# Sparse feed-forward: a block's rows and weights are requested together, results are loaded ahead of the stores

**Trace summary.** One profiled execution on the slowest core, in us unless ns is written; L12 is line 12 of the kernel. 1 busy time (PEld: TensorE's weight loads), 2 busy tenths in 40 slices (PEclk: granted clock), 3 DMA queues, 4 the chain that ended last, 5 costly groups with the idle time before them and its releaser, 6 DMA issues. The chain is left out here.

```text
span 2343.9 us, 44511 instructions
## 1 busy us (share of the span) xinstructions
PE 1759.1 (75%) x14195; PEld 1455.7 (62%) x14195; DVE 1366.8 (58%) x2994; ACT 1095.1 (47%) x1820; POOL 1066.5 (46%) x1400
## 2 busy tenths in 40 slices
PE   5999999999999999999999455565555555555530
PEld 4888888888888888888887344444443443344420
DVE  7777777778787878777777244452222222222244
ACT  2555555555555555555555243343332332233333
POOL 3455555555454646464646366641222222222254
PEclk9999999999999999999999677887676667666775
DMA  2222222222222222222222445442222222222224
GB/s 45 66 61 67 60 67 60 67 61 63 64 62 66 60 67 60 67 60 67 60 67 50 124 133 167 137 155 76 78 82 105 81 81 85 99 81 81 91 83 134
DMA packets 131670, 190.15 MB, mean 81 GB/s; under 512 B 17973, under 2 KB 77287, under 8 KB 125594
## 3 DMA queue, kind: packets, MB, share of 16 engines
q1 hardware_dynamic: 122522, 172.51, 26.8%
q0 software_dynamic: 9088, 16.94, 2.2%
HBM read 86.17 MB, written 37.92 MB: 53 GB/s over the span
## 5 line engine op out<-in xcount | busy, mean ns | idle before, releaser
L288 POOL TENSOR_SCALAR_AFFINE_SELECT probs<-probs 128x256 f32<-128x256 f32 (+1 forms) x768 | 369.8, 500 | 519.2 <-ACT probs L372 512.3
L372 ACT ACTIVATE probs<-bank 128x512 f32<-128x512 f32 x768 | 451.2, 597 | 163.6 <-PE bank L653 159.0
L505 DVE TENSOR_REDUCE maxima<-bank 128x2 f32<-128x512 f32 (+1 forms) x768 | 480.6, 684 | 20.6 <-PE bank L640 15.3
L1411 DVE TENSOR_TENSOR h_lo<-h,h_hi 128x512 fp32r<-128x512 f32 x220 | 153.9, 700 | 462.1 <-ACT h_hi L1220 462.1
L653 PE MATMUL bank<-q_diag,k_stack 128*128 128x256 f32 (+1 forms) x2048 | 409.2, 307 | 13.4 <-ACT probs L372 12.9
L1140 POOL DMA_INDIRECT y_dram<-y_row,xin x156 | 167.4, 1073 | 524.1 <-DVE y_row L1367 486.0
L631 PE MATMUL bank<-k_diag,q_stack 128*128 128x256 f32 (+1 forms) x2048 | 371.3, 290 | 4.8 <-DMA k_diag<-k_stack 2.0
L653 PEld LDWEIGHTS bank<-q_diag,k_stack 128*128 128x128 f32 x2048 | 299.0, 193 | 25.1 <-issue 16.6
L631 PEld LDWEIGHTS bank<-k_diag,q_stack 128*128 128x128 f32 x2048 | 297.3, 192 | 23.2 <-DVE maxima L505 9.6
L1450 PE MATMUL bank<-ident,xin 128*128 128x128 f32 x220 | 53.3, 389 | 262.0 <-DMA xin<-xs_dram 260.6
L640 PE MATMUL bank<-causal,ident_bf 128*128 128x256 bf16 (+1 forms) x768 | 245.5, 320 | 0.0
(11 more groups left out here) (207 smaller groups left out, 3549.9 us busy)
## 6 DMA issues: line engine op xcount, KB each, us to landing
w_block<-w_dram SPq DMA_DIRECT2D x39, 1024.0 KB, 5.1
k_diag<-k_stack SPq DMA_DIRECT2D x256, 128.0 KB, 2.3
q_diag<-q_stack SPq DMA_DIRECT2D x256, 128.0 KB, 2.4
xin<-xs_dram SPq DMA_DIRECT2D x39, 260.0 KB, 4.5
rec<-x_dram SPq DMA_DIRECT2D x16, 512.0 KB, 6.6
w_dram<-fw_stage SPq DMA_DIRECT2D x8, 1024.0 KB, 5.2
y_in<-y_dram SPq DMA_DIRECT2D x16, 512.0 KB, 4.4
x_in<-in_attn_x SPq DMA_DIRECT2D x32, 128.0 KB, 2.2
```

Of the source, the lines that this page charges most:

```text
L288: nc.gpsimd.affine_select(out=v, in_=v, compare_op=ALU.is_ge, fill=0.0, base=0, pattern=[[0, v.shape[1]], [1, P]], channel_multiplier=-1). ...
L372: nc.scalar.activation(probs[g][:, j, :], exp_bank[j % 2][:], ACT.Exp, scale=SCALE).then_inc(exp_done, 1)
L505: nc.vector.reduce_max(dst, src, AX.X).then_inc(max_done, 1)
L1411: nc.vector.tensor_sub(h_lo[c % 4][:], h[c % 4][:], h_hi[c % 4][:]).then_inc(lo_done, 1)
```

**Starting point.**

| what | value |
|---|---|
| median of three runs | 2347.08 us (2344.01 to 2349.46) |
| profiled execution, its own time | 2345.7 us |
| its span | 2343.9 us |
| TensorE (PE) busy | 1759.1 us (75%) |
| VectorE (DVE) busy | 1366.8 us (58%) |
| ScalarE (ACT) busy | 1095.1 us (47%) |
| GpSimd (POOL) busy | 1066.5 us (46%) |
| DMA moved | 190.15 MB, mean 81 GB/s |

**Computes.**

```python
logits = xf @ gate_w + gate_b
top_w, top_i = jax.lax.top_k(logits, K)          # K = 2 of E = 8
gw = jax.nn.softmax(top_w, axis=-1).astype(xf.dtype)
combine = (gw[:, :, None] * jax.nn.one_hot(top_i, E, dtype=xf.dtype)).sum(axis=1)
out = jnp.zeros_like(xf)
for e in range(E):
    h = jax.nn.gelu(xf @ w1[e] + b1[e], approximate=False)      # 128 -> 512
    out = out + combine[:, e:e + 1] * (h @ w2[e] + b2[e])       # 512 -> 128
shared = jax.nn.gelu(xf @ ws1 + bs1, approximate=False) @ ws2 + bs2
...
x = _layernorm(x + ffn(x), axis=-1)
```

**Modification.** SP requests a block's weights and rows one after the other, for block b once pass b-4 is saved. `xin` has six buffers and not five. The buffers `y_in` for the results are no longer tensors of their own but lie in the four weight buffers, and the load of result group g+3 stands ahead of the store of group g and not behind it.

```diff
--- before.py
+++ after.py
@@ -790,7 +790,7 @@
     ZERO_ROW = E * REGION
     WC = 2 * HID
     SH, PACE = 16, 6
-    XS = 5
+    XS = 6
     WS = 4
 
     gate_w = sb("gate_w", [P, E])
@@ -857,7 +857,7 @@
     ends = sb("ends", [P, E], I32)
     bias_block = sb("bias_block", [P, HC + 1, NB])
 
-    y_in = [sb(f"y_in{i}", [P, 2, TT, C]) for i in range(3)]
+    y_in = [w_block[i][:].bitcast(F32)[:, :, 0:GT].rearrange("p c (t d) -> p c t d", d=C) for i in range(WS)]
     y_sum = [sb(f"y_both{i}", [P, TT, C]) for i in range(2)]
     res = [sb(f"res{i}", [P, TT, C]) for i in range(3)]
     stats = sb("stats", [P, TT, 6])
@@ -916,7 +916,7 @@
     table_step = sem("table_step")
     table_done = sem("table_done")
     zero_stored = sem("zero_stored")
-    y_loaded = [sem(f"y_loaded{i}") for i in range(3)]
+    y_loaded = [sem(f"y_loaded{i}") for i in range(WS)]
     y_added = sem("y_added")
     res_step = sem("res_step")
     veps_done = sem("ffn_veps_done")
@@ -1036,10 +1036,11 @@
             sp.wait_ge(zero_stored, 16 * (E + 1))
             for i in range(2):
                 sp.wait_ge(sent[i], 16 * 2 * RT * ROUTES // 2)
-            for b in range(NB):
+            for b in range(WS):
                 load_block(b)
-                if b >= 1 and b + WS - 1 < NB:
-                    load_block_weights(b + WS - 1)
+            for b in range(WS, NB):
+                load_block_weights(b)
+                load_block(b)
 
             for q in range(SH + NB, PASSES):
                 sp.wait_ge(row_done, q - XS + 1)
@@ -1049,21 +1050,20 @@
                 load_shared(q)
 
             def load_results(g):
-                if g >= 3:
-                    sp.wait_ge(y_added, g - 2)
-                sp.dma_start(y_in[g % 3][:], y_v[:, :, TT * g:TT * g + TT, :]).then_inc(y_loaded[g % 3], 16)
+                wait(sp, y_added, g - WS + 1)
+                sp.dma_start(y_in[g % WS], y_v[:, :, TT * g:TT * g + TT, :]).then_inc(y_loaded[g % WS], 16)
 
             for i in range(2):
                 sp.wait_ge(y_stored[i], 16 * TT * ((NB + 1 - i) // 2))
-            for g in range(3):
+            for g in range(WS - 1):
                 load_results(g)
             for g in range(NG):
+                if g + WS - 1 < NG:
+                    load_results(g + WS - 1)
                 sp.wait_ge(out_done, g + 1)
                 sp.dma_start(out_v[2 * g:2 * g + 2].rearrange("b p t c -> p b t c"),
                              out_sb[g % 2][:].rearrange("p (b t) c -> p b t c", b=2)
                              ).then_inc(out_stored[g % 2], 16)
-                if g + 3 < NG:
-                    load_results(g + 3)
             for i in range(2):
                 sp.wait_ge(out_stored[i], 16 * NG // 2)
 
@@ -1147,9 +1147,9 @@
 
             def add_results(g):
 
-                pool.wait_ge(y_loaded[g % 3], 16 * (g // 3 + 1))
+                pool.wait_ge(y_loaded[g % WS], 16 * (g // WS + 1))
                 wait(pool, veps_done, g - 1)
-                nc.gpsimd.tensor_add(y_sum[g % 2][:], y_in[g % 3][:, 0], y_in[g % 3][:, 1]).then_inc(y_added, 1)
+                nc.gpsimd.tensor_add(y_sum[g % 2][:], y_in[g % WS][:, 0], y_in[g % WS][:, 1]).then_inc(y_added, 1)
 
             add_results(0)
             for g in range(NG):
```

**Effect.** Run time went down by 15.9%.

| what | before | after |
|---|---|---|
| median | 2347.39 us (4 runs, 2344.01 to 2349.46) | 1973.22 us (4 runs, 1970.97 to 1974.05) |
| ratio | | 0.8406, 95% interval 0.8391 to 0.8420 |
| span of the profiled execution | 2343.9 us | 1971.5 us |
| granted clock, mean over the span | 0.868 | 0.946 |

A forecast was written before the change was run, and what follows sets the result against it. The prediction held that no engine bounds the expert passes, which wait for their own rows, requested too late on SP. From 2347 us it took 340 for expert passes and 18 for results: 1989, given as 1988 us, range 1955 to 2050.

The forecast's parts named there:

- both terms of the gain: About 340 us off the expert passes and 18 us off the results at the end of the kernel.
- The expert passes, 340 us: Expert passes: without the wait for rows and the restart at the lower clock, 39 passes lose about 340 us.
- The allowance: Expert passes: 8.3 us each instead of the shared pass's 8.04, for doubled DMA share and GpSimd about half busy.
- the 324 forecast: Expert passes after the change: 39 passes at 8.3 us each, 324 us.
- the 665 assumed: Expert passes before the change: 39 passes at 17.05 us each, about 665 us.
- the lead: Expert passes: the sixth row buffer is freed two passes before the weight wait ends, so the store wait should not bind.
- The results, 18 us: Results at the end: asking for loads one store earlier saves 24 us, of which 18 were counted.
- a ring: Results: load, add and store wait in a circle; three groups in it, not two, about 3.5 us each, not 5.1.
- That discount: Results: only 18 of the 24 us counted, since more transfers overlap.
- A clock that stays low (2130 us): Expert passes: the clock stays at its lower level, a pass costs about 12 us, the kernel about 2130 us.
- stores that hold the next save (2365 us): Expert passes: transfers collide, late result stores hold saves, a pass exceeds 17.5 us; about 2365 us; slower given 0.02.
- two such discounts, 12 and 6 us: Allowing 8.3 us, not 8.04, per expert pass, and counting 18 of 24 us for the results.

**Why the prediction was right.**

Predicted were 1988 us and a range of 1955 to 2050; 1973.22 us were measured, 15 us below. The mechanism was right, and both terms of the gain were sized a little small.

**The cause.** The prediction said that no engine bounds the expert passes, and that TensorE waits for rows which SP asks for too late, because their request stands behind a weight request that waits for the pass before. That is the main cause of the outcome: with the order of the requests changed alone, still with five row buffers, the kernel took 1998.66 us, 347.8 us less than before, and the waits of TensorE for rows fell from 36 with 260.6 us to one of 6.2 us.

**The expert passes, 340 us.** They gave 349.0 us. The prediction took 8.04 us a pass from a shared pass ahead of them and allowed 8.3 us for denser transfers and a busier GpSimd. It called that pass the last shared one; it was the last but one, and the last, which waits for the first block's rows, took 16.9 us. For the expert passes behind it the measure was the right one, as their rows now come early. The allowance was not needed: the DMA share rose from 0.24 to 0.55 and GpSimd was busy 49% of the time, as foreseen, yet a pass takes 8.0 us. In a pass of the changed kernel the rows were asked for 13.2 us before TensorE turned them, and their median time to land was 4.6 us; neither transfers nor GpSimd stood at the end of a wait of TensorE. From the last shared save to the last expert save the 39 passes took 312.0 us, 12 us less than the 324 forecast. The kernel before took 660.9 us there, 4 us less than the 665 assumed, which works the other way; with 1 us of rounding, 9 of the 15 us come from this term.

**The clock.** The prediction counted the return to the full clock in, as it took a pass that runs at full clock as its measure. The clock went from 0.70 to 1.00 in the stage. Its part was measured apart: with the requests as before and the wait of TensorE filled with 31 products that nothing reads, most passes took 15.6 us in place of 18.0, and the kernel 2268.74 us, 78.9 us less. So of the 10.0 us that a pass lost, about 2.4 were products at the lower level behind a wait, and 7.5 the wait itself. Counting the idle time alone would have given about 260 us for the expert passes, an estimate of about 2070 us for the kernel, and missed the range. The Trainium skill says in "TensorE: Matmul & The Clock Gate", section "HAM oscillation — how this bites in real kernels", that a kernel whose short groups of products are separated by waits for a transfer starts each group at the lower level again. The trace of the kernel before agrees: in one of its passes, behind a wait of 7.25 us, the products of 512 columns took 0.63 us, and only about 9 us later 0.39 us.

**The sixth buffer.** The prediction held that it is free two passes before the wait of the weights ends, so that the wait for stores does not bind, and that it gives the shared passes nothing. The wait did not bind and the shared passes gained nothing, but the lead was put too long. With the new order and five buffers the rows went out 6.0 us behind their weights and not 1.15 us, so the stores held them for 4.9 us; a sixth buffer waits for stores one pass of 8.0 us earlier, which leaves, as an estimate, 3 us and not two passes. Nor is it needed, as five buffers reached 1998.66 us without it, and the sixth alone left the kernel at 2345.78 us against 2346.44 us (ratio 0.9997, 0.9988 to 1.0007).

**The results, 18 us.** They gave 23.9 us: a group took 4.91 us and takes 3.31 us. The prediction had worked out 24 us from a ring in which three groups and not two share one round trip, and took off a quarter for overlapping transfers. That discount was mis-sized; with four result buffers and each load asked for one store earlier, and the block requests as before, the kernel took 2322.70 us, 23.7 us less. Longer transfers did not eat the gain: a load of results took 4.2 us to land where it had taken 4.4. Whether the earlier load alone, with three buffers, would have given the same was not run.

**The ways it might have failed.** A clock that stays low (2130 us) and stores that hold the next save (2365 us) did not come: the granted clock of the stage was 1.00, and the waits of the expert passes show none of VectorE for a store.

**What to carry to other kernels.**

Where one engine issues both requests, a request is as late as the latest wait that stands before it in program order: look for the wait whose releaser is a transfer that was asked for only one transfer time before its use, and move the request, before adding buffers. Here the order of the requests alone gave 347.8 us and a further row buffer alone nothing. When a wait of some microseconds repeats ahead of TensorE, price its removal by a pass of the same products that has no such wait, as the products behind the wait get faster too (2.4 us on top of 7.5 us here). And where a clean pass or a ring gives a number, a discount for more traffic needs a row that shows contention; here two such discounts, 12 and 6 us, were more than the whole miss of 15 us.

**What the runs showed of the hardware.**

In these runs the granted clock often fell behind short stops that followed each other closely. In the kernel before with its wait filled by 26 products, 1.4 us of idle time, 1.3 us of work and a stop of 1.3 us came in turn; the products behind ran at 1.2 GHz (0.63 us for 512 columns) for about 3 us in one pass followed in the trace, and a pass took 17.0 us on average over 33 passes. With 31 products, which left mostly 0.3 us in place of the 1.4 us, the clock fell in only 5 of 34 passes. The length of the idle time does not decide alone: two of the 34 passes had 0.85 and 0.95 us of it and took 15.7 and 15.6 us, without a drop. What decides stays open. In the changed kernel, where the stop of 1.3 us comes once in 8.04 us of otherwise unbroken work, the granted clock was 1.00 over 280 us. The Trainium skill, "TensorE: Matmul & The Clock Gate", section "A second HAM failure mode: psum-queue depth-cycling", describes a kernel in which frequent short idle times between groups of products make the clock swing. The runs with the filled wait agree, with the figures above.

At a DMA share of 0.55 and 191 GB/s the transfers landed as they had at 0.24 and 84 GB/s: the median of the 1 MB of weights was 5.0 us and not 5.1, that of the 260 KB of rows 4.6 us and not 4.5. In both kernels the rows are asked for about 1.15 us behind the weights. Standing that close has its price: with five row buffers and the new order of requests they mostly went out 6.0 us behind them, when the weights had had their 5.0 us to land, and the same 260 KB took 2.7 us.
